# First update of a graph network: edge attributes written by GpSimd, and a load issued ahead of the stores

### What does this kernel compute?

```python
x = _layernorm(x + _L0_gnn_ref(x, edge_attr_16, edge_attr_4, ..., edge_index), axis=-1)
```

### What was edited?

The four attribute operations of each place move from VectorE's update to GpSimd, ahead of its factors. The load of rows and shares stands ahead of the last round's stores on SyncE's queue; it now waits for the sums that read the buffer and for GpSimd's attributes, and VectorE waits for ScalarE's results of the last round before it overwrites the sums.

```diff
+def free_apart(eng, sem, value, passed):
+    if not (isinstance(value, int) and value == 0):
+        apart(eng, sem, value, passed)
...
                 def late(i):
                     for b in range(PLACES):
                         free(sp, x1_v[b], i)
+                        free_apart(sp, pre_done[b], i, passed)
                         sp.dma_start(x0[b][:, :, :], lanes(d["D0"], tile(i, b), K)).then_inc(x_in[b], 16)
                         sp.dma_start(share[b][:, :, :].rearrange("p k h -> p (k h)"), shares(i, b)).then_inc(x_in[b], 16)
...
                     messages(i)
                     early(i + 1)
+                    late(i)
                     stores(i - 1)
-                    late(i)
                 messages(iters - 1)
+                late(iters - 1)
                 stores(iters - 2)
-                late(iters - 1)
                 stores(iters - 1)
...
             def _(pool):
-                norm.pool_factors(pool, 0, x1_s, w["half"][:, :, 0:PAIR])
+                def attributes(i):
+                    n = i + 1
+                    for b in range(PLACES):
+                        free(pool, stored[b], 16 * i)
+                        apart(pool, x_in[b], 32 * n, passed)
+                        own = x0[b][:, :, C:C + 1]
+                        pool.tensor_tensor(ar[b][:, :, :], own, share[b][:, :, 4:5], ALU.mult).then_inc(ar_done[b], 1)
+                        pool.tensor_copy(x1[b][:, :, C:C + 1], own)
+                        pool.tensor_tensor(x1[b][:, :, C + 1:C + 2], own, own, ALU.mult)
+                        apart(pool, ar_done[b], n, passed)
+                        pool.tensor_tensor(x1[b][:, :, C + 2:C + 3], ar[b][:, :, :], ar[b][:, :, :],
+                                           ALU.mult).then_inc(x1_v[b], 1)
+
+                def last(i):
+                    attributes(i)
+                    norm.pool_factors(pool, i, x1_s, w["half"][:, :, 0:PAIR])
+
+                last(0)
                 with pool.Fori(1, iters) as i:
-                    norm.pool_factors(pool, i, x1_s, w["half"][:, :, 0:PAIR])
+                    last(i)
...
                         dve.wait_ge(x_in[b], 32 * n)
+                        free(dve, x1_s[b], i)
...
                     norm.vector(dve, i, pre, pre_done)
-                    for b in range(PLACES):
-                        free(dve, stored[b], 16 * i)
-                        dve.tensor_tensor(ar[b][:, :, :], x0[b][:, :, C:C + 1], share[b][:, :, 4:5], ALU.mult).then_inc(ar_done[b], 1)
-                        dve.tensor_copy(x1[b][:, :, C:C + 1], x0[b][:, :, C:C + 1])
-                        dve.tensor_tensor(x1[b][:, :, C + 1:C + 2], x0[b][:, :, C:C + 1], x0[b][:, :, C:C + 1], ALU.mult)
-                        dve.wait_ge(ar_done[b], n)
-                        dve.tensor_tensor(x1[b][:, :, C + 2:C + 3], ar[b][:, :, :], ar[b][:, :, :],
-                                          ALU.mult).then_inc(x1_v[b], 1)
```

### What does the profiler show before the change?

How to read it: one execution, slowest core, us unless ns; L and a number is a source line. 1 busy time by engine, 2 the same in 40 slices (tenths; PEclk the granted TensorE clock), 3 DMA queues, 4 the chain that set the end, 5 groups by cost and what they waited for, 6 DMA issues and landing times. The chain is left out here.

```text
span 6360.1 us, 143116 instructions
## 1 busy us (share of the span) xinstructions
PE 5049.9 (79%) x35130; PEld 4596.7 (72%) x35130; DVE 4831.9 (76%) x18856; ACT 2977.1 (47%) x8911; POOL 3261.7 (51%) x4777
## 2 busy tenths in 40 slices
PE   1999999998977858888845558888878888687876
PEld 0888998888855648888835557877767777677776
DVE  2778887777746549999979978788768888677776
ACT  0667776666656657777721223233222332233343
POOL 1567777777543347777712233333333333267776
PEclk9999999999989989999977679999989999899998
DMA  2333332222246653333316643333333333333333
GB/s 61 71 80 83 88 87 75 75 75 75 75 112 159 165 138 81 80 78 79 79 51 147 149 119 81 76 82 77 78 70 80 83 81 80 70 80 84 86 87 68
DMA packets 994774, 563.71 MB, mean 89 GB/s; under 512 B 459101, under 2 KB 984043, under 8 KB 994574
## 3 DMA queue, kind: packets, MB, share of 16 engines
q1 hardware_dynamic: 904596, 488.09, 30.4%
q0 software_dynamic: 75680, 58.03, 5.0%
q10 hardware_dynamic: 14400, 16.49, 0.7%
HBM read 371.20 MB, written 235.84 MB: 95 GB/s over the span
## 5 line engine op out<-in xcount | busy, mean ns | idle before, releaser
L2354 POOL DMA_INDIRECT l_xs<-D,l_slot x600 | 616.7, 1028 | 277.0 <-issue 229.2
L1059 ACT ACTIVATE nodes_tm<-nodes_b_t 128x384 f32<-128x384 f32 x1176 | 573.9, 488 | 291.7 <-PE nodes_b_t L1132 243.4
L1148 PE MATMUL nodes_b_y<-cw_node_mid,nodes_tm 128*128 128x320 f32 x1568 | 566.8, 444 | 85.3 <-DVE nodes_u L1000 61.1
L2150 POOL TENSOR_SCALAR l_n_ve<-l_n_mv 128x4 f32<-128x4 f32 x150 | 36.0, 240 | 1034.6 <-DVE l_n_mv L2141 1027.2
L1010 DVE BATCH_NORM_STATS2 nodes_st<-nodes_u 128x6 f32<-128x160 f32 x1568 | 413.0, 314 | 143.1 <-POOL nodes_dev L854 143.1
L2566 ACT ACTIVATE l_we<-l_bank 128x384 f32<-128x384 f32 x200 | 98.2, 491 | 809.3 <-PE l_bank L2626 809.3
L2681 PE MATMUL l_bank<-w_o_m,l_g 128*128 128x161 f32 x2400 | 381.9, 308 | 0.0
L2655 PE MATMUL l_bank<-l_eq,l_mid 128*128 128x128 f32 x2400 | 303.4, 280 | 91.6 <-DVE l_g L2514 52.7
L2514 DVE SCALAR_TENSOR_TENSOR l_g<-l_ind,l_g,l_bank 128x128 f32<-128x128 f32 x1200 | 345.3, 343 | 27.4 <-PE l_bank L2655 4.8
L2655 PEld LDWEIGHTS l_bank<-l_eq,l_mid 128*128 128x128 f32 x2400 | 279.2, 191 | 118.1 <-issue 118.1
L1000 DVE SCALAR_TENSOR_TENSOR nodes_u<-nodes_b_y,nodes_attr,nodes_xc 128x160 f32<-128x160 f32 x784 | 260.3, 374 | 136.0 <-PE nodes_b_y L1154 125.2
(11 more groups left out here) (472 smaller groups left out, 18971.0 us busy)
## 6 DMA issues: line engine op xcount, KB each, us to landing
nodes_xin<-in_xp SPq DMA_DIRECT2D x392, 160.0 KB
out_x<-nodes_res SPq DMA_DIRECT2D x392, 160.0 KB, 1.8
l_xd<-D SPq DMA_DIRECT2D x300, 163.0 KB, 2.8
B<-sources_x SPq DMA_DIRECT2D x300, 160.0 KB, 2.6
l_xs<-B SPq DMA_DIRECT2D x300, 160.0 KB
l_row<-dst_row SPq DMA_DIRECT2D x300, 128.5 KB, 3.2
D<-l_xo SPq DMA_DIRECT2D x200, 163.0 KB
D<-upd_x SPq DMA_DIRECT2D x100, 163.0 KB, 3.4
```

The source lines that it names most:

```text
L1059: act.activation(tm[b][:, :], b_t[b % SLOTS][:, 0:3 * P], ACT.Copy).then_inc(turned_out[b], 1)
L1148: pe.matmul(b_y[s], shared, mid[l][:, :], start=True, stop=False)
L2354: pool.indirect_dma_start(xs[b][:, k, :], None, d[f"D{l}"], bass.IndirectOffsetOnAxis(ap=slot[b][:, k:k + 1], axis=0), bounds_check=top, o ...
```

### How fast was the old version?

| | |
|---|---|
| time, median of 3 runs | 6338.74 us (6338.52 to 6343.51) |
| profiled execution | 6361.66 us, span 6360.1 us |
| stretch of the first update shown | 3341 to 3760 us, 419 us |
| VectorE busy in it | 381.29 us |
| TensorE busy in it, granted clock | 225.49 us, 0.70 |
| GpSimd busy in it | 124.97 us |
| ScalarE busy in it | 85.23 us |
| DMA share in it | 0.61 |

### Did it help?

The edit hardly moved the run time (-0.43%).

The changed kernel takes 6313.73 us (median of 7 runs, 6302.02 to 6320.99) against 6338.74 us before (7 runs, 6327.96 to 6344.76): 0.9957 of the time, 95% interval 0.9947 to 0.9967, which is 21 to 34 us.

A forecast was written before the change was run, and what follows sets the result against it. VectorE was taken to set the first update's pace. 6338.7 us less 28.8 for the attributes and 2 for the load gave 6308; with 6 us given back, the forecast was 6314 us, range 6305 to 6331.

The forecast's parts named there:

- main cause: First update: VectorE sets the pace, so moving its sixteen attribute operations to GpSimd gives 28.8 us over 25 rounds.
- VectorE set the pace, the attributes cost it 1.15 us a round: First update: without the attribute operations on VectorE, a round falls from 17.09 to 15.94 us.
- The two terms: First update: 28.8 us from attributes leaving VectorE, and 2 us from moving the load ahead, mostly in the last round.
- SyncE's queue would need 15.4 us a round to issue 24 loads and four stores: SyncE's queue, first update: loads at 0.55 us each, stores some 2.2 us, fitting into 15.94 us with little to spare.
- GpSimd had room for the attributes: GpSimd, first update: attributes some 5 us with waits, factors about 4 us, one 2 us stall; about 11 us a round.
- The rival: First update: GpSimd's stalled small operations make factors late; round about 18.5 us, costing 35 us, 6374 us; slower given 0.07.
- The 6 us given back: First update: allowance of 6 us for a nearly full issue queue and small collisions between GpSimd and VectorE.

### Why was the prediction right?

It gave 6314 us, and 6313.73 us was measured. Its main cause held, but it put 28.8 of 30.8 us down to one of the two moves, and the runs show that it takes both. That the figure was met to 0.3 us is luck: runs of one kernel differ by more than 15 us, and the gain of 29.5 us read from the trace would have given 6309 us.

**The main cause.** VectorE had two limits almost on top of each other. Its own work, 17.1 us a round with sixteen small attribute operations and about 1 us of waiting for TensorE in it, set the pace. Right behind it came a chain from its statistics through GpSimd's factors, ScalarE, the four stores and the load queued behind them, back to its sums. The change took 1.1 us off the first and broke the second, so the round fell from 17.12 to 16.01 us and the stage (first to last sum of the first update) from 413.5 to 384.0 us. With the attributes moved alone the chain set the round, at 16.58 us (stage 12.1 us shorter), and VectorE waited 13.7 us ahead of its sums where it had waited 2.7 us. With the load moved alone a round took 17.08 us (stage 3.9 us shorter). Together the two moves gave 29.5 us, 13.5 us more than the sum of both alone. The times agree: with both moves the kernel took 0.9957 of the time before (interval 0.9947 to 0.9967), with the attributes alone 0.9988 (0.9979 to 0.9998), with the load alone 0.9995 (0.9986 to 1.0004).

**VectorE set the pace, the attributes cost it 1.15 us a round: right.** A round of 15.94 us was forecast, 16.01 us was measured. The matrices, sums and statistics up to the products took 8.73 us in most rounds before (attributes included) and 7.58 us after, 1.15 us less. The missing 0.07 us lies in the sums of runs, which took 5.57 us in nearly every round before and mostly 5.2 to 5.4, 5.6 or 5.95 us after. VectorE there waits for TensorE, whose granted clock now changes from round to round: from the first product to the next round's first matrix it was 0.78, 0.70 and 0.65 of full speed (2.4 GHz; the other level is 1.2 GHz) on average in three rounds of the changed kernel, in which these sums took 5.24, 5.59 and 5.95 us, and 0.71 in each of three rounds before, at 5.57 or 5.58 us. In all VectorE waited 27.0 us for TensorE, against 25.7 us.

**The two terms were added as if independent: the step that was off.** The prediction took 28.8 us for the attributes and 2 us for the load. The load ahead of the stores was worth more: without it half of the 1.11 us a round was lost to waiting for the load. The prediction used the new order when it let the stores find their data finished, but did not see that the old order would have eaten the first term. A wait of 2.7 us in 419 us had looked like proof that the load was not a limit; it only said that it was not the later one. The sign was in the trace of before: the last load of a round was issued at 3546.58 and its sums began at 3549.13, only 2.55 us later.

```profile
3546.58 0.38 SPq L2209 DMA_DIRECT2D upd_share<-AL  x1
...
3549.13 0.28 DVE L2290 SCALAR_TENSOR_TENSOR upd_pre<-upd_x,upd_b_y 128x128 f32<-128x128 f32 x1
```

With the attributes moved alone the same load was issued at 3581.32, VectorE waited for it, and its sums began at 3583.70, 2.38 us later; in the six rounds in which VectorE waited for this load there, it was 2.3 to 2.7 us. So the kernel before had next to no slack at this place. That the round still fell to 16.58 us goes with a shorter stall of GpSimd in the same chain: its operation beside VectorE's products took 1.31 us there and 2.23 us before.

**SyncE's queue would need 15.4 us a round to issue 24 loads and four stores: the term was too small.** A round without a wait is issued in 15.85 us (from 3583.33 to 3599.18 in the changed kernel): 24 loads at 0.54 us, against 0.55 us forecast, but 2.9 us and not 2.2 us from the first of the four stores to the next load. Against VectorE's 16.01 us it fits with 1% to spare.

**GpSimd had room for the attributes: right.** In a round of the changed kernel's trace it was ready 3.2 us before the statistics, and sixteen more such operations a round made no difference (ratio 0.9960 against 0.9957). The rival, 35 us lost to GpSimd's operations stalling beside VectorE, did not come: they do stall there (see the last section), but in time that GpSimd had to spare.

**The 6 us given back for a nearly full queue and small collisions.** In the stage only 1.3 us of it was lost: 29.5 us against the sum of 30.8 us. The median fell by 25.0 us, and the interval of the ratio (21 to 34 us) holds both figures, so the trace and not the timing says that this allowance was not needed.

### What carries over to other kernels?

That an engine hardly waits for a transfer does not mean that the transfer has slack: compare the time from its issue to its first use with the time it takes to land before counting on work removed from that engine. Follow the chain that comes back to the engine through other engines, stores and queued loads, and if its length is near the round, break it in the same change. After such a gain, look at once for the next limit: here SyncE's queue issues for 15.85 us of a 16.01 us round, so less work on VectorE alone would by this bring at most about 0.16 us a round more, which no run tried.

### What did the runs show of the hardware?

How a small GpSimd operation is delayed beside VectorE depends on what VectorE runs. Three attribute operations in the changed kernel's timeline, two beside VectorE's matrices and one after them, when VectorE has gone on to its sums:

```profile
3554.56 0.42 DVE L2118 TENSOR_TENSOR upd_eq<-upd_row,upd_eint 128x256 f32<-128x256 int32 x1
3554.66 0.37 POOL L2248 TENSOR_TENSOR upd_ar<-upd_x,upd_share 128x2 f32<-128x2 f32 x1
3554.90 0.42 DVE L2119 TENSOR_TENSOR upd_ind<-upd_row 128x256 f32<-128x256 int32 x1
3554.98 0.38 POOL L2249 COPY upd_x<-upd_x 128x2 f32<-128x2 f32 x1
...
3555.32 0.19 POOL L2250 TENSOR_TENSOR upd_x<-upd_x 128x2 f32<-128x2 f32 x1
```

Beside the matrices each GpSimd operation takes 0.37 to 0.38 us and starts 0.32 to 0.34 us after the one before, one for each matrix of VectorE; after them it takes 0.19 us. Beside the products, which like the matrices read two tiles of SBUF, it does not get in between them: in the changed kernel one of the operations for the factors, started at 3544.79, took 1.31 us, until the products were over, and in the kernel before another took 2.23 us, against 0.20 and 0.24 us elsewhere. VectorE shows no loss by it: its matrices start 0.33 to 0.34 us apart in both kernels.

The Trainium skill, "SBUF — State Buffer", section "SBUF: two separate sides", says that VectorE and GpSimd share one pair of ports as an exclusive lock, taken also by a VectorE instruction with two SBUF inputs against a GpSimd one that reads SBUF, and that the loser blocks for the whole instruction. The 0.37 to 0.38 us beside the matrices agrees with a wait for one instruction; the 1.31 and 2.23 us beside the products are longer than any one of them (0.28 us and less), so there GpSimd lost to several in a row. Why the two differ, no run here shows.
